# One-core block of involution and mixture of experts: experts' numbers loaded one a visit, normalised columns on VectorE

### Which function is being tuned?

```python
x = x + _L0_conv_ref(_ln_c(x), ...)
t = _to_tokens(x)
t = t + _L0_ffn_ref(_ln_t(t), ...)
```

### What was edited?

1. Loads. `load_expert_of` loads one number. TensorE loads the number of tile i in visit i, behind the second product of tile i-1, a visit ahead of its use. ScalarE loads that of tile i+1 behind the gelus of tile i; the next block's first is loaded in visit 35. VectorE loads in `stage`, directly ahead of the copy that uses it. An engine so makes 210 loads in place of 24.
2. `apply2` goes from ScalarE to VectorE: eight `tensor_scalar` operations (multiply by rstd, add the shifted mean, both one value per partition) for each half, in beats 54 and 58.
3. `apply1` goes the same way for the ten units from the fifth on: eight operations in beat 1 (unit 2n+3, for n over 0) or in beat 37 (unit 2n+4). Units 0 to 3 stay on ScalarE.

Cut to its core:

```diff
-        LOADS = (0, 9, 18, 27, NT)
+        def load_expert_of(eng, engine, n, i):
+            if i == 0:
+                eng.wait_ge(soft_step, SOFT * n + 31)
...
-                te[n % 2][0:1, i:hi], engines=[engine], min_val=0, max_val=(E - 1) * ROW,
+                te[n % 2][0:1, i:i + 1], engines=[engine], min_val=0, max_val=(E - 1) * ROW,
...
@@ ScalarE
-            def apply2(n, g):
...
             def gelus(n, i):
-                if loads_at(i):
-                    experts.update(load_experts_of(act, mybir.EngineType.Activation, n, i))
...
+            def next_expert(n, i):
+                if i + 1 < NT:
+                    experts[n, i + 1] = load_expert_of(act, mybir.EngineType.Activation, n, i + 1)
+                if i == NT and n + 1 < LAST:
+                    experts[n + 1, 0] = load_expert_of(act, mybir.EngineType.Activation, n + 1, 0)
...
                 if i < NT:
                     gelus(n, i)
+                next_expert(n, i)
...
-                    if o in (1, 3, 5, 7) and 2 * n + 3 < UNITS:
-                        apply1(2 * n + 3, o - 1, o + 1)
-                    if o in (37, 39, 41, 43) and 2 * n + 4 < UNITS:
-                        apply1(2 * n + 4, o - 37, o - 35)
+                    if n == 0 and o in (1, 3, 5, 7):
+                        apply1(3, o - 1, o + 1)
...
@@ VectorE
+            def apply2(n, hf):
+                dve.wait_ge(rstd2_ready, 2 * n + hf + 1)
...
+                for k in range(8):
+                    c = 8 * hf + k
+                    ins = dve.tensor_scalar(tn[:, c * C:(c + 1) * C], t_row[n % 3][:, c * C:(c + 1) * C],
+                                            rs2[:, k:k + 1], nb2[:, k:k + 1], ALU.mult, ALU.add)
+                    if k % 4 == 3:
+                        ins.then_inc(tn_ready, 1)
+            def apply1(u):
+                rs, nb = (rs2, nb2) if early_set2(u) else (rs1, nb1)
+                dve.wait_ge(rstd1_ready, u + 1)
+                for k in range(8):
+                    ins = dve.tensor_scalar(unit_cols(u, k, 1)[:, 0, :], unit_cols(u, k, 1)[:, 0, :],
+                                            rs[:, k:k + 1], nb[:, k:k + 1], ALU.mult, ALU.add)
+                ins.then_inc(xn_ready, 1)
...
             def stage(n, i):
-                if loads_at(i):
...
+                experts[n, i] = load_expert_of(dve, mybir.EngineType.DVE, n, i)
...
+                    if o == 1 and 2 * n + 3 < UNITS and n:
+                        apply1(2 * n + 3)
+                    if o == 37 and 2 * n + 4 < UNITS:
+                        apply1(2 * n + 4)
...
+                    if o in (54, 58):
+                        apply2(n, (o - 54) // 4)
@@ TensorE
             def second_product(n, i):
-                if loads_at(i):
-                    experts.update(load_experts_of(pe, mybir.EngineType.PE, n, i))
...
                 if i:
                     second_product(n, i - 1)
+                if i < NT:
+                    experts[n, i] = load_expert_of(pe, mybir.EngineType.PE, n, i)
```

More of the change, by code:

```diff
@@ L345, in load_experts_of @@
             _, values = nc.values_load_multi_w_load_instructions(
-                te[n % 2][0:1, i:hi], engines=[engine], min_val=0, max_val=(E - 1) * ROW,
+                te[n % 2][0:1, i:i + 1], engines=[engine], min_val=0, max_val=(E - 1) * ROW,
                 skip_runtime_bounds_check_because="each value is a count of experts, at most E - 1 by a minimum, times ROW")
-            return {i + k: v for k, v in enumerate(values)}
+            return values[0]
         def row_of(at):
@@ L830, in gelus @@
                     ins = act.activation(hT_at(n, i)[:, f * 128:(f + 1) * 128], h_at(i)[:, f * 128:(f + 1) * 128], ACT.Gelu,
-                                         bias=row_of(experts[i])[:, 2 * HID + f:2 * HID + f + 1])
+                                         bias=row_of(experts[n, i])[:, 2 * HID + f:2 * HID + f + 1])
                 ins.then_inc(gelu_done, 1)
+            def next_expert(n, i):
[3 more added lines that the diff above has]
+                    experts[n + 1, 0] = load_expert_of(act, mybir.EngineType.Activation, n + 1, 0)
             def expert_visit(n, i):
@@ L878, in _ @@
                     take_pair(0, 0)
+                    experts[0, 0] = load_expert_of(act, mybir.EngineType.Activation, 0, 0)
                 if visit(beat):
@@ L949, in moments2 @@
                         ve2_ready, parts)
+            def apply2(n, hf):
+                dve.wait_ge(rstd2_ready, 2 * n + hf + 1)
+                if n == 0 and hf == 0:
+                    for half in range(2):
+                        dve.wait_ge(zeros_out[half], 16 * ZEROS[half])
+                    dve.wait_ge(rows_zero, 16 * 6)
+                if n and hf == 0:
+                    dve.wait_ge(scattered, 16 * 2 * COLS * n)
+                for k in range(8):
[11 more added lines that the diff above has]
+                ins.then_inc(xn_ready, 1)
             def take_conv(t):
@@ L1159, in stage @@
                 m = NT * n + i
-                if loads_at(i):
-                    for k, at in load_experts_of(dve, mybir.EngineType.DVE, n, i).items():
-                        experts[n, k] = at
+                experts[n, i] = load_expert_of(dve, mybir.EngineType.DVE, n, i)
                 if m >= 4:
@@ L1475, in second_product @@
                     mm = pe.matmul(y_at(i), hT_at(n, i)[:, f * 128:(f + 1) * 128],
-                                   row_of(experts[i])[:, HID + f * C:HID + (f + 1) * C], start=(f == 0), stop=(f == 1),
+                                   row_of(experts[n, i])[:, HID + f * C:HID + (f + 1) * C], start=(f == 0), stop=(f == 1),
                                    skip_group_check=True)
```

### What does the profiler show before the change?

The page is one execution under the profiler, slowest core; times in us unless marked ns, Lnnn a source line. Parts: engine busy times, 40 slices in busy tenths (PEclk is TensorE's granted clock), DMA queues, the critical chain, the costliest instruction groups (busy, mean ns, idle before and its releaser), DMA issues.

```text
span 1039.9 us, 30602 instructions
## 1 busy us (share of the span) xinstructions
PE 917.6 (88%) x11582; PEld 809.3 (78%) x11582; DVE 448.2 (43%) x1637; ACT 558.2 (54%) x1170; POOL 425.2 (41%) x473
## 2 busy tenths in 40 slices
PE   1779748898899998999899999999979998799998
PEld 0667637777788888898788988888978997578677
DVE  6412131432454354643635346453356336433355
ACT  3444514446676645766557665666565553544331
POOL 4000010470117565175743756356571757300461
PEclk9977765788999986999979988899999999699999
DMA  6557774364728474484836848376564622310112
GB/s 159 128 120 161 263 176 92 73 172 121 171 53 213 129 167 114 115 240 110 186 89 157 221 109 189 97 182 169 129 155 109 183 83 82 97 40 21 40 48 65
DMA packets 172847, 135.83 MB, mean 131 GB/s; under 512 B 63830, under 2 KB 159350, under 8 KB 172256
## 3 DMA queue, kind: packets, MB, share of 16 engines
q1 hardware_dynamic: 158930, 110.46, 43.3%
q0 software_dynamic: 12288, 22.04, 8.1%
q10 hardware_dynamic: 1486, 1.38, 0.6%
HBM read 85.59 MB, written 48.23 MB: 129 GB/s over the span
## 4 chain that ended last, share of the span: by engine, by line
PE 61%; SPq 9%; ACT 8%; issue 8%; DMA 4%; DVE 3%; POOL 3%; ACTq 2%; DVEq 2%; POOLq 0%
PE kg L1391 13%; PE kg L1355 12%; PE hy L1475 8%; PE hy L1463 7%; SPq L451 6%; PE kg L1521 5%; PE kg L1506 5%; PE kg L1403 3%; ACT kb L775 3%; PE misc L1426 3%; ACT tn L790 2%; PE hy L1454 2%; DVEq L345 1%; PE misc L1416 1%; POOL xrows L673 1%
## 5 line engine op out<-in xcount | busy, mean ns | idle before, releaser
L775 ACT ACTIVATE kb<-kg 112x896 f32<-112x896 f32 x220 | 201.9, 919 | 165.1 <-PE kg L1355 163.6
L673 POOL DMA_INDIRECT xrows<-tn,pos x192 | 183.6, 956 | 214.5 <-issue 119.0
L693 POOL DMA_INDIRECT got<-yrows,pos x192 | 182.2, 949 | 199.2 <-issue 131.1
L1355 PE MATMUL kg<-rT,wk 98*112 98x112 f32 x1760 | 252.7, 309 | 12.1 <-ACT kb L775 6.5
L1355 PEld LDWEIGHTS kg<-rT,wk 98*112 98x112 f32 x1760 | 218.2, 198 | 31.4 <-issue 20.3
L830 ACT ACTIVATE hT<-hy,table 128x128 f32<-128x128 f32 x420 | 131.6, 368 | 146.4 <-PE hy L1463 128.5
L1391 PE MATMUL kg<-kb,win 112*32 112x64 f32 x6272 | 199.1, 290 | 11.3 <-ACT kb L775 9.4
L1391 PEld LDWEIGHTS kg<-kb,win 112*32 112x32 f32 x6272 | 168.9, 128 | 31.9 <-issue 18.4
L1475 PE MATMUL hy<-table,hT 128*128 x840 | 141.5, 294 | 24.6 <-issue 11.9
L1475 PEld LDWEIGHTS hy<-table,hT 128*128 128x128 f32 x840 | 119.7, 205 | 31.1 <-issue 31.0
L1174 DVE TENSOR_TENSOR yo<-hy,table 128x128 f32<-128x128 f32 x210 | 60.8, 289 | 191.3 <-PE hy L1475 187.8
(11 more groups left out here) (140 smaller groups left out, 849.0 us busy)
## 6 DMA issues: line engine op xcount, KB each, us to landing
win<-xpad SPq DMA_DIRECT2D x56, 784.0 KB
xin<-xrows SPq DMA_DIRECT2D x48, 256.0 KB
yrows<-yo SPq DMA_DIRECT2D x48, 256.0 KB
t_row<-in_x_dram SPq DMA_DIRECT2D x64, 112.0 KB
xpad<-xs SPq DMA_DIRECT2D x240, 28.0 KB
out_dram<-t_row SPq DMA_DIRECT2D x56, 112.0 KB
xs<-in_x_dram SPq DMA_DIRECT2D x48, 112.0 KB
xrows<-tn SPq DMA_DIRECT2D x4, 896.0 KB, 13.6
```

The lines of the kernel that those rows point to most:

```text
L673: pool.indirect_dma_start(xrows[n % 2], bass.IndirectOffsetOnAxis(ap=pos[n % 2][:, i:i + 1], axis=0), tn[:, c * C:(c + 1) * C], None) \
L693: pool.indirect_dma_start(got[:, slot * C:(slot + 1) * C], None, yrows[n % 2], bass.IndirectOffsetOnAxis(ap=pos[n % 2][:, k * COLS + c:k * ...
L775: act.activation(kb[:, lo:lo + 8 * PATCHES].rearrange("p (h k) -> p h k", h=2), kg_set[set_of(Q, p)][0:WIN, :].rearrange("p (h k) -> p h k ...
L1355: mm = pe.matmul(to[0:WIN, i * PATCHES:(i + 1) * PATCHES], wk[:, at:at + WIN], r[:, :, :, b4 + i], start=True, stop=True, skip_group_check ...
```

### How fast was the old version?

| | us |
|---|---|
| median of the timed runs | 1051.68 |
| lowest, highest | 1040.14, 1053.71 |
| profiled execution, own time | 1042.01 |
| profiled execution, span | 1039.9 |
| TensorE matmul busy | 917.6 (88%) |
| ScalarE busy | 558.2 (54%) |
| VectorE busy | 448.2 (43%) |
| GpSimd busy | 425.2 (41%) |

### Did it help?

New time over old: 0.972, so faster.

The changed kernel takes 1021.0 us (median of four runs, 1019.4 to 1022.9); the one before, run beside it, took 1052.7 (1040.1 to 1055.4). The ratio is 0.972, with an interval of 0.966 to 0.979: 2.8% faster. The profiled execution took 1021.2 us, 20.8 less than the 1042.0 of before. The medians lie further apart, because the profiled execution of before is one of its fastest and that of the changed kernel is an ordinary one.

A forecast was written before the change was run, and what follows sets the result against it. Second halves were held by TensorE's load "issue" and a GpSimd gather-mix-logits chain. First halves -2, gathers -7.5, late logits +3, round one -1 gave -7.5, with clock about -10: 1032 on profile time, 1037 as median; range 1010 to 1062.

The forecast's parts named there:

- rival 1: Second halves: gathers don't hold them, so 53 us become the 47 without apply1; about 1013 us; chance 0.33.
- The 5 us that I added for scatter: Whole run: half the 10 us between profile and median before, taking 1032 on profile time to 1037.
- What a number costs: Loads on each engine: one number 0.33 to 0.56 us by the line through eight and nine; 0.5 taken.
- Rival 2: TensorE's loads: cost goes by the load, about 0.9 us or more decides; near 1090 us at 1.1; chance 0.10.
- VectorE's loads and the gathers: Second halves: shorter loads ahead of the mixes let the gather chain gain 1.5 us in each of five rounds.
- its 78 us buy nothing: ScalarE: 192 columns leave it, 78 us; nothing bought in first halves, nor at the transposition, which waits for logits.
- Round 1: Second half of the first round with visits, without gathers: load 1.6, gelu waits 1.5, 2 lost; -1 us.
- The wait for GpSimd's rstd1: Beat 37, first round with visits: rstd1 comes later than the beat, 2 us lost once.
- my own sign of being wrong: Second halves: the forecast is wrong if they fall to 46 us or less.
- Late logits: Last two rounds, beat 58: tn's block on VectorE makes the logits end 1.4 us later each, +3 us together.
- VectorE's columns: Normalisation columns on VectorE: 0.21 us each, 1.7 for a block of eight, 40 us in all (38 to 67).
- Rival 3: Beats 54 and 58: VectorE's column blocks stop GpSimd, 3.4 us in five rounds; 1054 us; chance 0.12.

The follow-up runs named there:

- apply2_on_act: The changed kernel with tn's columns (apply2) back on ScalarE in beats 55, 56, 60 and 61: 1031.0 us, 0.974 of the kernel before.
- loads_only: The changed kernel with apply1 and apply2 back on ScalarE in their old beats, keeping the one-number loads: 1040.6 us, 0.991 of the kernel before.
- pool_extra: The changed kernel with two more unused powers on GpSimd among each round's gathers, beats 47 and 50: 1038.0 us, 0.990 of the kernel before.
- logits_early: The changed kernel with a round's first logits moved from beat 62 to beat 58, ahead of tn's second block: 998.2 us, 0.954 of the kernel before.

### Why was the prediction right or wrong?

The time, 1021.0, lies in the stated range, but below the forecast's own 1025 to 1045, and the change is faster by more than 2%, to which I gave 0.38; I had 0.50 for the same. The range held by its lower side, which stood there for rival 1, and rival 1 is not what happened: in that the range was lucky. By the profile I had 10 us and there were 20.8. The 5 us that I added for scatter did not come: the changed kernel's profiled execution lies at its median.

*What a number costs.* The line gave 0.33 to 0.56 us, of which I took 0.5; it is 0.30 on TensorE and VectorE and 0.28 on ScalarE. The Trainium skill, "DMA: Bandwidth & Descriptors", section "Latency and other measured facts", puts the floor of such a load at about 600 ns; the median here is half of that. So "issue" before the second product fell not to 15 us but to 2.7, VectorE's idle time before the copy fell to 31.9 where I had let it rise to 73, and a first half won 0.9 us, where I had 0.4. Rival 2 had its deciding point right (near 0.9 us; at 1.0 the gain is gone), but not its price: near 1090 us for a load of 1.1, where 1.7 gave 1098.

*VectorE's loads and the gathers.* I had 1.5 us in each of five rounds from shorter loads ahead of the mixes. That step failed: with the loads alone, the 17th gather of rounds 2 to 4 comes 32.9, 27.9 and 28.0 us after the first visit, before 30.0, 27.9 and 30.2, and the second halves are no shorter, not even in round 4 with its gathers 2.2 us ahead.

*ScalarE.* This is the step that failed most. I wrote that what holds the second half isn't ScalarE, from its 33 us busy of 53, and that its 78 us buy nothing. The blocks of beats 41 and 43 lie within the second half, among the gelus, and hold up the mixes; back on ScalarE, they go with 2.2, 4.3 and 2.0 us more in rounds 2 to 4. It was to be seen in the earlier trace rows, whose 5.3 us of waits for gelus I priced at 1.5 for one round, and in the 47 us of the half without first normalisation beside 53, which I kept for a rival and put down to the waits at large. Round 1 won 5.0 where I had 1: TensorE's idle time there went from 6.3 to 2.7 us and its busy time from 43.9 to 42.5. The wait for GpSimd's rstd1, a loss of 2 us in my sum, came ahead of the round's first visit: 4.1 us on VectorE, up to 228.27. By my own sign of being wrong (46 us or less) this second half was one; the next four stayed above 51.

*Late logits.* The delay was right: I had 1.4 us for each of the last two rounds, and against apply2_on_act it is 1.3 and 1.2. That it is what made the second half of round 5 longer, 48.6 to 51.1, isn't shown: apply2_on_act, without that delay, took 51.1 there too, and loads_only 50.1. The granted clock of this half is 0.96 before and 0.87 after. What I did not draw from it: TensorE's wait there is not one of several but the one that takes in whatever else is won. It grew by 16.5 us.

*VectorE's columns.* A block of eight takes 2.14 us, not 1.7, inside the bounds of 0.2 to 0.35 for one; together 51.4 us, not 40. VectorE's busy time rose by 62.3 us in all, ScalarE's fell by 70.3, not 78.

*Rival 1.* As told it was wrong, for the gathers do hold the changed kernel (pool_extra). But they hold it by a line's place, and without that its 47 us are reached, and passed.

*Rival 3.* Gathers stayed 0.31 us apart beside a block. The Trainium skill, "SBUF — State Buffer", section "Who interferes with whom", says that tensor_scalar can run in a two-port mode, and that then whichever of VectorE and GpSimd issues first blocks the other fully, so that rival 3 was possible by it and not sure. The rows at 748.06 and 749.39 do not show such a block for these columns.

### What carries over to other kernels?

An engine's share of a stretch doesn't clear it: look at what stands directly ahead of the work that others wait for, as two columns of 0.88 us stood ahead of a gelu while ScalarE was busy for 33 of 53 us. And when several changes free time, follow it to the next wait that all of them run into; here 16.5 us went into one, beside the 20.8 that were won, and a small operation late in an in-order engine's program ended it. Moving that line ahead of work that it doesn't need was worth 1.9%, no less than the larger half of the change (1.5%).

### What did the hardware show beyond that?

A load's price goes with its numbers, with next to no fixed part: 0.30 us for one, 1.00 for four, 1.70 for seven by the medians, 2.1 for nine. The nine that took TensorE 853 ns there don't fit this, and no run tells why. And a wait of TensorE can come with a slower clock that outlasts it. Stretches of 5 us around the wait at 749 in the changed kernel (columns as above):

```profile
740.00:745.00 5.00, 4.81 (x46) 4.57 (x45) 3.35 (x19) 2.97 (x8) 3.78 (x5) 1.00 0.89 206
745.00:750.00 5.00, 2.54 (x12) 2.10 (x10) 3.25 (x12) 1.81 (x4) 4.08 (x5) 0.66 0.33 91
750.00:755.00 5.00, 2.01 (x12) 2.04 (x12) 3.22 (x13) 0.54 (x1) 3.78 (x5) 0.50 0.36 98
755.00:760.00 5.00, 5.00 (x72) 4.60 (x73) 2.11 (x6) 1.54 (x3) 3.17 (x4) 0.50 0.19 51
```

The clock was lower already before the wait at 749, behind 1.50 us of idle time (the row at 746.65); that wait of 3.94 us lies within the slow stretch, and behind it TensorE worked for 5 us on end at 0.50, the lower of its two levels (1.2 GHz). Round 5 of logits_early has a wait of 1.60 us in the first place (the row at 728.31) and none in the second:

```profile
692.60:737.90 45.30, 42.60 (x567) 39.27 (x566) 28.07 (x106) 24.89 (x55) 32.08 (x34) 0.96 0.63 152
```

Its second half was granted 0.96, that of the changed kernel 0.87. So a part of what the moved line won is clock; how much, no run separates.
